# The row maximum of a softmax as the bias of ScalarE's exponent, one exponent for each group of keys

### What does this kernel compute?

```python
def local_attention(q, k, v):            # in each of 2 blocks
    sim = jnp.einsum('bhwid,bhwjd->bhwij', bq, bk)
    mask = (i < j) | (i > j + WINDOW) | (j == -1)
    sim = jnp.where(mask, -jnp.finfo(sim.dtype).max, sim)
    attn = jax.nn.softmax(sim, axis=-1)
    out = jnp.einsum('bhwij,bhwjd->bhwid', attn, bv)
...
def _L1_attn_ref(x, Wq, Wk, Wv, Wo, bo):
    scores = jnp.where(causal, jnp.einsum('bhqd,bhkd->bhqk', q, k), -jnp.inf)
    attn = jax.nn.softmax(scores / np.sqrt(DK), axis=-1)
    ctx = jnp.einsum('bhqk,bhkd->bhqd', attn, v)
...
x = L0_attn_x
xn = _layernorm(x)
x = x + _L0_attn_ref(xn, ...) * _silu(_L0_ffn_ref(xn, ...))
xn = _layernorm(x)
x = x + _L1_attn_ref(xn, ...) * _silu(_L1_ffn_ref(xn, ...))
```

### What was edited?

The subtraction on VectorE is taken out. Its reduction writes the negated maximum, ScalarE's exponent reads the scores from the PSUM bank with that column as its per-row bias, and since a bias holds for one group of keys a unit takes four exponents of 128 columns or two of 256. The bank is now free when the exponents are done. The durations in `PARTS` and the rules of the order function are changed to match, so that the order of the engines' lists is laid out anew; a counter of VectorE's steps shrinks (76 to 36 a turn).

```diff
-    "S": (("PE", 1.4), ("DVE", 2.8)), "E": (("ACT", 0.6),), "T": (("PE", 0.5), ("ACT", 0.6)),
+    "S": (("PE", 1.4), ("DVE", 1.4)), "E": (("ACT", 1.3),), "T": (("PE", 0.5), ("ACT", 0.6)),
...
-    "bS": (("PE", 1.4), ("DVE", 2.8)), "bE": (("ACT", 0.6),), "bT": (("PE", 0.5), ("ACT", 0.6)),
+    "bS": (("PE", 1.4), ("DVE", 1.4)), "bE": (("ACT", 0.9),), "bT": (("PE", 0.5), ("ACT", 0.6)),
...
         if kind in ("S", "bS") and e == "PE" and scored:
-            t.append(handed(scored[-1], "DVE"))
+            t += [handed(unit_item("E", u), "ACT") for u in pair_units(scored[-1])]
...
-D_FIRST_STEPS, D_A_STEPS, P_A_STEPS = 48, 76, 24
+D_FIRST_STEPS, D_A_STEPS, P_A_STEPS = 32, 36, 24
...
                 for i in range(2):
-                    pe.wait_ge(s_free.sem(n + i), s_free.reuse(hs, n + i))
+                    pe.wait_ge(exp_done.sem(n + i), exp_done.reuse(hs, n + i))
...
-            def exponentials(hs, n):
-                act.wait_ge(s_free.sem(n), s_free.did(hs, n))
-                act_fn(PR[:, n % 4, :], PR[:, n % 4, :], ACT.Exp).then_inc(exp_done.sem(n), 1)
+            def exponentials(hs, n, ns):
+
+                act.wait_ge(max_done.sem(n), max_done.did(hs, n))
+                act.sem_inc(act_settled, 1)
+                for i in range(ns):
+                    keys = slice(i * 512 // ns, (i + 1) * 512 // ns)
+                    last = act_fn(PR[:, n % 4, keys], Sb[n % 2][:, keys], ACT.Exp, bias=MX[:, n % 4, i:i + 1])
+                last.then_inc(exp_done.sem(n), 1)
...
-                        exponentials(hs, sec.S[*of])
+                        exponentials(hs, sec.S[*of], 4)
...
-                        exponentials(hs, sec.S["b", *of])
+                        exponentials(hs, sec.S["b", *of], 2 if of[1] else 4)
...
-            def less_maxima_of_pair(hs, n, turned, ht, ns):
-
-                before = steps[1]
-                scores = [Sb[i][:].rearrange("p (s k) -> p s k", s=ns) for i in range(2)]
-                maxima = [MX[:, (n + i) % 4, 0:ns] for i in range(2)]
+            def maxima_of_pair(hs, n, turned, ht, ns):
                 for i in range(2):
                     dve.wait_ge(s_full.sem(n + i), s_full.did(hs, n + i))
-                    V.tensor_reduce(maxima[i], scores[i], AX, ALU.max).then_inc(dstep, 1)
-                    steps[1] += 1
-                for i in range(2):
-                    dve.wait_ge(dstep, steps[0] + before + i + 1)
+
                     for u in turned[i]:
                         dve.wait_ge(t_full.sem(u), t_full.did(ht, u))
-                    V.tensor_tensor(PR[:, (n + i) % 4, :].rearrange("p (s k) -> p s k", s=ns), scores[i],
-                                    maxima[i].unsqueeze(2).broadcast_to([P, ns, 512 // ns]), ALU.subtract)\
-                        .then_inc(s_free.sem(n + i), 1)
+                    V.tensor_reduce(MX[:, (n + i) % 4, 0:ns], Sb[i][:].rearrange("p (s k) -> p s k", s=ns), AX, ALU.max,
+                                    negate=True).then_inc(max_done.sem(n + i), 1)
```

More of the change, by code:

```diff
@@ L474, in gated_layers @@
         m_full, m_free = pair("m_full"), pair("m_free")
-        s_full, s_free = pair("s_full"), pair("s_free")
+        s_full, max_done = pair("s_full"), pair("max_done")
         o_free = pair("o_free")
@@ L646, in gated_layers @@
         dve_settled, pool_settled, sp_settled = sem("dve_settled"), sem("pool_settled"), sem("sp_settled")
-        dstep, pstep = sem("dstep"), sem("pstep")
+        dstep, pstep, act_settled = sem("dstep"), sem("pstep"), sem("act_settled")
         stats_done, rstd_done = sem("stats_done"), sem("rstd_done")
@@ L1360, in _ @@
             V = nc.vector
-            for events in (m_free, s_free, o_free, ss_done, rope_done, c_stats, c_yo):
+            for events in (m_free, max_done, o_free, ss_done, rope_done, c_stats, c_yo):
                 events.begin(dve)
@@ L1510, in run @@
                         n = sec.S[l, b, 2 * qt]
-                        less_maxima_of_pair(hs, n, [sec.turned_before(n + i - 4) for i in range(2)], ht, 4)
+                        maxima_of_pair(hs, n, [sec.turned_before(n + i - 4) for i in range(2)], ht, 4)
                     if kind == "O":
@@ L1585, in run @@
                         n = sec.S["b", b, q, 2 * h]
-                        less_maxima_of_pair(hs, n, [sec.turned_before(n + i - 4) for i in range(2)], ht, 2 if q else 4)
+                        maxima_of_pair(hs, n, [sec.turned_before(n + i - 4) for i in range(2)], ht, 2 if q else 4)
                     if kind == "bN":
```

### What does the profiler show before the change?

One profiled execution on the slowest core, in us unless ns is written; L12 is line 12 of the kernel. 1 busy time (PEld: TensorE's weight loads), 2 busy tenths in 40 slices (PEclk: granted clock), 3 DMA queues, 4 the chain that ended last, 5 costly groups with the idle time before them and its releaser, 6 DMA issues.

```text
span 999.5 us, 20389 instructions
## 1 busy us (share of the span) xinstructions
PE 757.2 (76%) x6807; PEld 531.8 (53%) x6808; DVE 640.4 (64%) x1550; ACT 483.6 (48%) x908; POOL 382.9 (38%) x492
## 2 busy tenths in 40 slices
PE   2688886599879867979897699879858968877600
PEld 1356564367657734666675467647746745444300
DVE  2675765487668665967685597497547744555634
ACT  1354544265676643575655374566435644333201
POOL 4551632560335053415131561181031661333365
PEclk9799898699999997999999799999978998999955
DMA  5600000000000000000000000000013441211112
GB/s 147 194 1 1 1 1 1 1 1 2 2 1 2 2 0 3 2 1 2 1 2 1 1 1 2 1 1 2 2 60 100 129 148 52 59 47 47 33 55 76
DMA packets 43878, 29.63 MB, mean 30 GB/s; under 512 B 7698, under 2 KB 41484, under 8 KB 43532
## 3 DMA queue, kind: packets, MB, share of 16 engines
q1 hardware_dynamic: 41740, 24.23, 8.3%
q0 software_dynamic: 2048, 4.20, 1.4%
HBM read 18.98 MB, written 9.44 MB: 28 GB/s over the span
## 4 chain that ended last, share of the span: by engine, by line
PE 36%; DVE 21%; issue 15%; POOL 12%; ACT 8%; DVEq 3%; POOLq 2%; DMA 1%; SPq 1%; ACTq 0%
PE psM L812 16%; ACT arena L1177 4%; DVE arena L1498 4%; PE psS L842 4%; PE psS L881 3%; PE psT L851 3%; POOL arena L1879 3%; PE psO L812 3%; DVE PR L1390 3%; POOL arena L1822 2%; POOL arena L1825 2%; DVEq L1694 2%; POOL xg_scratch L1861 2%; DVE arena L1489 2%; POOL RS L1804 2%
## 5 line engine op out<-in xcount | busy, mean ns | idle before, releaser
L812 PE MATMUL psM<-arena 128*128 128x128 f32 (+6 forms) x1040 | 294.5, 423 | 43.9 <-DVE arena L1498 22.2
L1177 ACT ACTIVATE arena<-psT 128x512 f32<-128x512 f32 (+2 forms) x344 | 168.4, 510 | 180.4 <-PE psT L1141 46.0
L812 PEld LDWEIGHTS psM<-arena 128*128 128x128 f32 (+3 forms) x1040 | 148.5, 195 | 101.3 <-DVE arena L1498 39.3
L1177 ACT ACTIVATE arena<-psM 128x512 f32<-128x512 f32 (+2 forms) x192 | 97.8, 523 | 145.8 <-PE psM L812 144.8
L1803 POOL TENSOR_SCALAR RS<-MV 128x1 f32<-128x1 f32 (+1 forms) x80 | 18.3, 229 | 357.8 <-DVE MV L1531 199.6
L1384 DVE TENSOR_REDUCE MX<-psS 128x4 f32<-128x512 f32 (+1 forms) x160 | 102.7, 683 | 64.5 <-PE psS L842 36.7
L1822 POOL TENSOR_TENSOR arena<-arena,powm 128x8 f32<-128x8 f32 x64 | 109.0, 1704 | 5.3
L1177 ACT ACTIVATE PR<-PR 128x512 f32<-128x512 f32 x160 | 93.4, 626 | 24.4 <-DVE PR L1390 24.2
L851 PE MATMUL psT<-ident,PR 128*128 128x128 f32 x640 | 92.8, 278 | 12.7 <-ACT arena L1177 7.7
L1390 DVE TENSOR_TENSOR PR<-psS,MX 128x512 f32<-128x512 f32 x160 | 102.3, 680 | 0.0
L851 PEld LDWEIGHTS psT<-ident,PR 128*128 128x128 f32 x640 | 72.1, 142 | 38.9 <-issue 29.2
(11 more groups left out here) (176 smaller groups left out, 1121.3 us busy)
## 6 DMA issues: line engine op xcount, KB each, us to landing
arena<-in_L_ffn_w SPq DMA_DIRECT2D x50, 128.0 KB, 2.3
xg_scratch<-zeros SPq DMA_DIRECT2D x12, 256.0 KB, 3.6
arena<-xg_scratch SPq DMA_DIRECT2D x12, 256.0 KB, 2.7
yg_scratch<-arena SPq DMA_DIRECT2D x24, 128.0 KB, 1.8
arena<-in_L_ffn_wqkv SPq DMA_DIRECT2D x2, 768.0 KB, 4.8
arena<-in_L_ffn_ln_g SPq DMA_DIRECT2D x1, 1024.0 KB, 7.2
arena<-in_L_ffn_ln_b SPq DMA_DIRECT2D x1, 1024.0 KB, 10.0
out<-arena SPq DMA_DIRECT2D x8, 128.0 KB, 1.8
```

Of the source, the lines that this page charges most:

```text
L812: return nc.tensor.matmul(o, lhsT, rhs, start=start, stop=stop)
L1177: return nc.scalar.activation(o, i, f, **kw)
```

### How long did it take before?

| | before |
|---|---|
| median of 3 runs | 999.48 us (998.94 to 1003.29) |
| the profiled execution | 1001.29 us, span 999.5 us |
| TensorE (PE) busy | 757.2 us, 76% |
| VectorE (DVE) busy | 640.4 us, 64% |
| ScalarE (ACT) busy | 483.6 us, 48% |
| GpSimd (POOL) busy | 382.9 us, 38% |
| mean granted TensorE clock | 0.909 |

### Faster or slower?

The kernel now needs 6.3% more time.

| | before | after |
|---|---|---|
| median | 999.24 us (10 runs) | 1062.28 us (10 runs, 1057.82 to 1066.14) |
| ratio | | 1.0626, 95% interval 1.0599 to 1.0653 |
| span of the profiled execution | 999.5 us | 1056.3 us |
| mean granted TensorE clock | 0.909 | 0.894 |

The changed kernel is 6.3% slower. These lines are from the page of the changed kernel: busy time of each engine with its share of the span, and the groups that the change touches with its table loads (count | busy us, mean ns | idle before).

What follows compares the result with a forecast made beforehand. Between 30 and 735 us no engine is full; PE, with the most work, waits most often for VectorE. 12 us off those waits, 5 back for ScalarE and 2 for score banks: about 5 us less, 994 us, range 976 to 1016.

Steps and rivals of the forecast that it cites:

- 109 us off VectorE: On VectorE: the change removes 160 subtractions of 0.68 us, about 109 us of work.
- 94 us on ScalarE: On ScalarE: the split exponents add 96 x 0.77 + 64 x 0.31, about 94 us of work.
- the estimated 1.4: On ScalarE: a unit's four exponents of 128 columns were estimated at 1.4 us, against 0.63 us for its one exponent.
- 0.94: On ScalarE: two activations of 256 columns with a bias, 0.47 us each, make 0.94 us a unit.
- The rival that was named: PE's in-order list stands at early score items; a third of 64 us exposed, about 1014 us; slower by over 0.5%: 0.32.
- The gain that was expected on TensorE's waits for VectorE: VectorE loses about a sixth of its work; a fifth off 45 us of PE waits and smaller like ones, 12 us.
- the one for ScalarE: ScalarE has a fifth more work, in blocks up to 2.8 us in which its copies queue; 5 us given back.
- 2 for the banks: Score banks freed about 0.8 us later a pair, at most 64 us over 80 pairs, mostly hidden; 2 us back.

### Why was the prediction wrong?

The prediction was 994 us, slightly faster, with a range up to 1016; measured were 1062.28 us. It costed the new softmax's instructions and took the order in which the engines run their items as given. That is the step that failed: the sum had no term for the new order, although the diff lays the order out anew, and this term came to about 54 us.

- **The main cause: the change lays out all engines' lists anew, and the new lists are poor ones.** The diff alters the table of durations, and one rule (when a score bank counts as free), of the function that lays out each engine's list. With the softmax's new instructions kept and only two table entries altered (1.3 to 1.1 us and 0.9 to 0.8 us) the kernel took 1008.05 us: 54 of the 63 us of loss are the lists'. With the new lists and the old softmax it took 1106.38 us (part of this is that the lists were made for another softmax), and with one entry moved away from the measured length (1.3 to 1.4 us) 1030.19 us. Even the old softmax goes from 987.01 to 1033.18 us when the length of VectorE's part, one number in two entries, goes from 2.6 to 2.7. These steps of tens of microseconds follow no direction of the entry: exponents at 1.1, 1.3 and 1.4 us gave 1008, 1062 and 1030 us.
- **What a poor list looks like.** A middle turn (from the VectorE addition that ends the second of the four turns to the one that ends the third) grew from 187.7 to 204.8 us with the same 1568 matmuls: 10.3 us more idle time of TensorE, and 6.7 us more busy time, at a granted clock of 0.91 in place of 0.95. With the better entries the same instructions took 183.5 us, 30.6 us of it idle, at 0.96. The added idle time is waiting for VectorE (21.4 to 31.3 us, with ScalarE's 7.9 to 7.5), spread over products that the change does not touch: the gated product in the feed-forward (3.5 to 7.5 us) and normalised rows ahead of two groups of transposes (0.5 to 6.6 us, and none to 5.3). It is in no single instruction, and so the sum over instructions missed it.
- **The terms of the sum.** The prediction took 109 us off VectorE and put 94 us on ScalarE. Measured: 89.7 us less on VectorE and 69.6 us more on ScalarE; by group, 62 us more for the exponents (93.4 to 155.7 us) and 12.8 us for table loads, with overlaps counted twice. The 109 us counted each subtraction at its single length, 0.68 us, while neighbours overlap: in the kernel before, two reductions and two subtractions in a row took 2.49 us, where four single lengths make 2.73. An exponent of 128 columns lasted 387 ns, but eight back to back took 2.17 us, 1.08 us a unit and not the estimated 1.4; four of 256 columns took 1.56 us, 0.78 a unit and not 0.94. This miss was in the change's favour. The Trainium skill, page "ScalarE: Activation LUTs", section "What ACT_TABLE_LOAD costs", puts an ACTIVATE with a bias per partition at about 280 ns + 0.833 ns a column, an estimate of 387 ns for 128 columns and 493 ns for 256: the trace's means are 387 and 481 ns.
- **The rival that was named**, score banks held until the exponents end, so that TensorE stands at the item that writes the next scores, for 1014 us, is a real cost but was not the one paid. In the changed kernel score items waited 7.9 us for banks (9.8 us before). It was paid where the lists ignore it: with the new softmax in the old lists they waited 79.3 us, and the kernel took 1116.4 us. So the lists have to allow for the later freeing, and the changed ones did; whether the changed rule does this without the changed table was not tried.
- **The gain that was expected on TensorE's waits for VectorE** (12 us) does not show in the changed kernel, where those waits grew. With the better entries they shrank: from 130 us to the end of the last turn TensorE waited 55.7 us for VectorE, against 72.9 before, and 37.5 us for ScalarE, against 24.8. So both terms had the right sign, and the one for ScalarE, 5 us and 2 for the banks, was too small. The order differs between these two kernels as well, so the split is not clean: the old softmax with the entries 2.6 and 0.7 waited 67.6 and 18.6 us.
- **What the new softmax costs by itself** shows behind the turns, where the last turn's attention runs beside the experts' weights. With the better entries the last turn ended at 728.9 us, against 735.7 before, but from there to the end it took 273.8 us, against 263.8. All of this lies ahead of the first expert (up to 829.0 us in one kernel and 825.3 in the other: 100.1 us against 89.6, granted clock 0.82 against 0.86), and TensorE waited 6.4 us in it for the exponents to free a score bank, a wait that the kernel before does not have there. The old softmax with the other entries took 263.6 and 262.5 us from there. In the changed lists, the same for both, the new softmax took 280.2 us and the old one 270.8. So with the order held fixed, in lists made for it, the new softmax still took 9.4 us longer here. How this divides between bank waits and clock was not tried.
- **What stays open.** Which softmax is better with the best lists for each. The fastest of the three lists laid out for the new one took 1008.05 us, of the three for the old one 987.01 us; as one number moved by 0.1 us makes steps of 32 and 46 us, so few lists settle no ranking. Nor were the table and the rule of the order function tried apart from each other.

The order function itself would have told. Its own reckoned length of a middle turn, which is a figure of the program and not of the chip, against the measured one:

| kernel | reckoned us | measured us | all sections, reckoned us | median of the kernel |
|---|---|---|---|---|
| before (2.8, 0.6) | 192.4 | 187.7 | 801 | 999.24 |
| after (1.3, 0.9) | 205.1 | 204.8 | 850 | 1062.28 |
| new softmax (1.1, 0.8) | 181.3 | 183.5 | 787 | 1008.05 |
| new softmax (1.4, 0.9) | 191.6 | 189.6 | 824 | 1030.19 |
| old softmax (2.6, 0.7) | 178.8 | 181.0 | 772 | 987.01 |
| old softmax (2.7, 0.7) | 203.2 | 203.9 | 824 | 1033.18 |

In brackets stand the altered entries: exponents of a unit in the first and in the second layer for the new softmax, VectorE's part and the exponent for the old. For lists that were laid out for their softmax, reckoned and measured turns agree within 5 us, over a spread of 26. One middle turn is not the whole kernel: with 1.4 and 0.9 it is only 2 us longer than before, and the kernel is 30 us slower. All sections together (the four turns and the last turn's attention behind them) go from 801 to 850 us with the change, most of the 63 us measured, and they put the three lists of each softmax in the measured order. Between the two softmaxes they fail: 787 us against 801, where the chip took 1008.05 against 999.24.

### What carries over to other kernels?

When a diff touches what lays out the order of the work, a table of durations or a rule, treat it as a new order and cost that first: the step here was 54 us for two entries, while the kernel with the better entries, new instructions and all, is 9 us from the one before. Compare two mechanisms only over several orders each, or take for each the one with the shortest reckoned length over all sections, since this order, which is laid out step by step from the item that can start first, jumped by 3% and by nearly 5% when one duration moved by 0.1 us. And keep order and mechanism together: a buffer that is freed later has to be known to the order (79.3 us of waits where it was not).

### What did the runs show of the hardware?

Short activations in a row take less time than their single lengths add up to: eight exponents of 128 columns with a bias took 2.17 us, 0.27 us each where one lasts 0.39, and four of 256 columns 1.56 us where one lasts 0.48. So a unit of 512 columns as four exponents with a bias cost 1.08 us and as two 0.78 us, against 0.57 us for one without a bias (0.63 us alone, two in a row 1.15 us), which read SBUF where the others read PSUM.

A table load was 1.28 us in every kernel, and in a stretch of the changed kernel without gaps (491 to 501 us) the next activation started 0.02 us behind the load, the load itself 0.01 to 0.02 us behind the activation before. The ten loads that the changed kernel had more than before did not decide the time: with the new softmax, a kernel with 58 of them took 1030.19 us and one with 56 took 1062.28.

TensorE's time for the matmuls of a middle turn ran from 153 to 167 us in these kernels, with the granted clock at 0.96 in the first and 0.88 in the last. The four turns above 200 us had 0.88 to 0.91 and the four below 190 us 0.92 to 0.96, but not in strict order: the shortest turn, 181.0 us, had 0.92. In the changed turn 6.7 of the 17.0 us were busy time, at 0.91 in place of 0.95. Whether the idle time brings the lower clock no run here tests.
